# Cross-attention: layer normalisation one step further ahead, the input turned in mid-step, each layer's bias scaled on its own

### Which function is being tuned?

```python
def _L0_xattn_ref(x, context, Wq, Wk, Wv, Wo, bo):   # 8 heads; L1: the same with 16
    q = (x @ Wq).reshape(B, Sq, h, d).transpose(0, 2, 1, 3)
    k = (context @ Wk).reshape(B, -1, h, d).transpose(0, 2, 1, 3)
    v = (context @ Wv).reshape(B, -1, h, d).transpose(0, 2, 1, 3)
    attn = jax.nn.softmax(jnp.einsum('bhid,bhjd->bhij', q, k) * d ** (-0.5), axis=-1)
    out = jnp.einsum('bhij,bhjd->bhid', attn, v)
    return out.transpose(0, 2, 1, 3).reshape(B, Sq, h * d) @ Wo + bo
x = x + _L0_xattn_ref(_layernorm(x, axis=-1), ctx_768, ...)
x = x + _L0_ffn_ref(_layernorm(x, axis=-1), ...)
x = x + _L1_xattn_ref(_layernorm(x, axis=-1), ctx_768, ...)
...
```

### What was edited?

- VectorE makes the statistics of sequence n+2 in step n (it made those of n+1), behind maxima and shifts; the normalised input of n+1 is made at the start of step n from statistics of the step before. It has two buffers by step parity. In the 16-head stage the gathers are one further ahead too.
- TensorE turns the input behind the turned values, into bank 0; ScalarE copies it behind the values' copies. The turned input has two buffers.
- The 16-head stage has its score chunks as 4, 6 and 6 heads instead of 6, 6 and 4.
- Each stage scales its own bias, and ScalarE waits for that one alone.

```diff
+        def ln_apply_one(dve, s, n, u):
+            dve.wait_ge(s.rstd, n + 1)
+            at_least(dve, s.xt_ps, n - 1)
+            dve.tensor_scalar(xn[:, u, :], tile(n), mv[:, u, 0, 0:1], rstd[:, u, 0:1], ALU.subtract, ALU.mult)\
+               .then_inc(s.xn, 1)
...
+            def turn_input(n, u):
+                pe.wait_ge(s.xn, n + 1)
+                at_least(pe, s.shift, (n - 1) * C + 1)
+                pe.transpose(bank[0][:, 384:512], xn[:, u, :], ident[:, :]).then_inc(s.xt_ps, 1)
...
-                if within(n, 0, NB):
-                    pe.wait_ge(s.xn, n + 1)
-                    at_least(pe, s.shift, (n - 1) * C + a.xt_chunk + 1)
-                    pe.transpose(bank[a.xt_chunk][:, 384:512], xn[:, 0, :], ident[:, :]).then_inc(s.xt_ps, 1)
                 if within(n, 0, NB - 2):
                     for c, (h, k) in enumerate(a.product_chunks):
...
                         ins.then_inc(s.v_ps, 1)
+                if within(n, 0, NB):
+                    turn_input(n, u)
...
-            act.wait_ge(const.ybias, 2)
+            act.wait_ge(const.ybias, a.layer + 1)
...
+            def copy_input(n, u):
+                act.wait_ge(s.xt_ps, n + 1)
+                at_least(act, s.s_ps, (n - 1) * C)
+                nc.scalar.copy(xnT[:, u, 0:P], bank[0][:, 384:512]).then_inc(s.xt_sb, 1)
...
             ln_rstd(pool, s, 0, 0, 1)
+            ln_rstd(pool, s, 1, 1, 1)
             if a.layer:
                 gather(2, 0)
+                gather(3, 1)
...
-                if within(n, 0, NB - 1):
-                    ln_rstd(pool, s, n + 1, 1 - u, 1)
-                if a.layer and within(n, 0, NB - 3):
-                    gather(n + 3, 1 - u)
+                if within(n, 0, NB - 2):
+                    ln_rstd(pool, s, n + 2, u, 1)
+                if a.layer and within(n, 0, NB - 4):
+                    gather(n + 4, u)
...
+            dve.wait_ge(a.load, 16 * 5)
+            dve.tensor_scalar(ybias_n[:, a.layer:a.layer + 1], ybias[:, a.layer:a.layer + 1],
+                              1.0 / a.product_chunks[0][1], None, ALU.mult).then_inc(const.ybias, 1)
             arrive(0, 0)
             ln_stats(dve, s, 0, 0, 1)
-            ln_apply(dve, s, 0, 0, 1, s.xt_ps)
-            if a.layer == 0:
-                for b in attn:
-                    dve.wait_ge(b.load, 16 * 5)
...
+            arrive(1, 1)
+            ln_stats(dve, s, 1, 1, 1)
+            ln_apply_one(dve, s, 0, 0)
...
                 if within(n, 0, NB - 1):
-                    arrive(n + 1, 1 - u)
-                    ln_stats(dve, s, n + 1, 1 - u, 1)
+                    ln_apply_one(dve, s, n + 1, 1 - u)
...
-                if within(n, 0, NB - 1):
-                    ln_apply(dve, s, n + 1, 1 - u, 1, s.xt_ps)
+                if a.layer == 0 and isinstance(n, int) and n == FIRST - 2:
+                    dve.wait_ge(loads.x, 16)
+                if within(n, 0, NB - 2):
+                    arrive(n + 2, u)
+                    ln_stats(dve, s, n + 2, u, 1)
...
-                Attention(1, 2, 16, ((0, 6), (6, 6), (12, 4)), ((0, 3), (3, 3), (6, 2)), ((0, 4), (4, 4), (8, 2)))]
+                Attention(1, 2, 16, ((0, 4), (4, 6), (10, 6)), ((0, 3), (3, 3), (6, 2)), ((0, 4), (4, 4), (8, 2)))]
```

More of the change, by code:

```diff
@@ L334, in __init__ @@
                 self.wide = sum(k for _, k in turn_chunks) * P
-                self.xt_chunk = next(c for c, (_, k) in enumerate(score_chunks) if k == 4)
                 self.load = (loads.attn0, loads.attn1)[layer]
@@ L515, in step @@
                         at_least(pe, s.shift, (n - 1) * C + c + 1)
-                        pe.matmul(bank[c][:, 0:k * S2], xnT[:, 0, 0:P],
+                        pe.matmul(bank[c][:, 0:k * S2], xnT[:, u, 0:P],
                                   keys(a, q)[:, u, h:h + k, :].rearrange("p h j -> p (h j)"),
@@ L548, in step @@
                 u, q = j % 2, j // 2
[L549 to L552, removed]
                 if within(n, 0, NB - 2):
@@ L562, in step @@
                           .then_inc(s.v_sb, 1)
+                if within(n, 0, NB):
+                    copy_input(n, u)
                 if within(n, 0, NB - 2):
@@ L629, in arrive @@
                     hold(dve, added, m + 1)
+            dve.wait_ge(a.load, 16 * 5)
+            dve.tensor_scalar(ybias_n[:, a.layer:a.layer + 1], ybias[:, a.layer:a.layer + 1],
+                              1.0 / a.product_chunks[0][1], None, ALU.mult).then_inc(const.ybias, 1)
             arrive(0, 0)
             ln_stats(dve, s, 0, 0, 1)
-            ln_apply(dve, s, 0, 0, 1, s.xt_ps)
-            if a.layer == 0:
-                for b in attn:
-                    dve.wait_ge(b.load, 16 * 5)
-                    dve.tensor_scalar(ybias_n[:, b.layer:b.layer + 1], ybias[:, b.layer:b.layer + 1],
-                                      1.0 / b.product_chunks[0][1], None, ALU.mult).then_inc(const.ybias, 1)
+            arrive(1, 1)
+            ln_stats(dve, s, 1, 1, 1)
+            ln_apply_one(dve, s, 0, 0)
             def heads_of(ap):
@@ L643, in step @@
             def step(n, u):
-                if a.layer == 0 and isinstance(n, int) and n == FIRST - 1:
-                    dve.wait_ge(loads.x, 16)
                 if within(n, 0, NB - 1):
-                    arrive(n + 1, 1 - u)
-                    ln_stats(dve, s, n + 1, 1 - u, 1)
+                    ln_apply_one(dve, s, n + 1, 1 - u)
                 if within(n, 0, NB):
```

### What does the profiler show before the change?

The page is one execution under the profiler, slowest core; times in us unless marked ns, Lnnn a source line. Parts: engine busy times, 40 slices in busy tenths (PEclk is TensorE's granted clock), DMA queues, the critical chain, the costliest instruction groups (busy, mean ns, idle before and its releaser), DMA issues.

```text
span 1750.9 us, 26638 instructions
## 1 busy us (share of the span) xinstructions
PE 1342.7 (77%) x7807; PEld 1068.3 (61%) x7808; DVE 898.7 (51%) x2540; ACT 724.1 (41%) x1565; POOL 362.8 (21%) x545
## 2 busy tenths in 40 slices
PE   3898867009989999999977998772399874777679
PEld 3788857006768888888865666561166542555546
DVE  0666766000005667776774567575023335777653
ACT  1666642004425666666631333330133232444331
POOL 1111111760003222222210000223500181222110
PEclk9999985559999999999975899775599855888679
DMA  7000010112310000000030000010111110000001
GB/s 215 30 0 0 0 36 1 51 63 85 108 55 19 13 10 12 12 12 12 10 143 8 6 9 3 1 43 20 39 41 40 32 41 2 1 1 0 0 4 44
DMA packets 56146, 53.51 MB, mean 31 GB/s; under 512 B 12619, under 2 KB 46459, under 8 KB 55355
## 3 DMA queue, kind: packets, MB, share of 16 engines
q1 hardware_dynamic: 49947, 40.22, 7.6%
q0 software_dynamic: 6144, 12.60, 2.3%
HBM read 33.45 MB, written 19.33 MB: 30 GB/s over the span
## 4 chain that ended last, share of the span: by engine, by line
PE 53%; DVE 17%; issue 14%; POOL 10%; ACT 2%; DMA 2%; SPq 2%; DVEq 1%; POOLq 1%; ACTq 0%
PE bank L366 12%; POOL slots_x L1600 5%; DVE sb_top L653 5%; PE bank L1423 4%; PE bank L1879 4%; PE bank L1431 3%; PE bank L1780 3%; PE bank L1770 3%; PE bank L507 3%; PE bank L492 3%; PE bank L516 2%; PE bank L1897 2%; DVE sb_xn L321 2%; PE bank L1280 2%; POOL sb_xall L1613 1%
## 5 line engine op out<-in xcount | busy, mean ns | idle before, releaser
L366 PE MATMUL bank<-sb_ctxT,sb_fold 96*128 (+1 forms) x1536 | 231.6, 302 | 29.5 <-ACT sb_hid L377 19.8
L366 PEld LDWEIGHTS bank<-sb_ctxT,sb_fold 96*128 96x128 f32 x1536 | 215.5, 197 | 32.1 <-ACT sb_hid L377 20.1
L653 DVE TENSOR_REDUCE sb_top<-bank 128x4 f32<-128x308 f32 x160 | 85.8, 536 | 145.9 <-PE bank L516 145.9
L313 POOL TENSOR_TENSOR sb_ve<-sb_mv,sb_epss 128x1 f32<-128x1 f32 (+1 forms) x104 | 20.6, 198 | 574.7 <-DVE sb_mv L308 574.7
L545 ACT ACTIVATE sb_score<-sb_score 128x308 f32<-128x308 f32 x160 | 81.8, 511 | 122.8 <-DVE sb_score L655 122.8
L468 PEld LDWEIGHTS bank<-sb_work 128*128 128x128 f32 x960 | 119.1, 195 | 9.4 <-issue 0.8
L468 PE MATMUL bank<-sb_work 128*128 128x128 f32 x960 | 119.8, 278 | 0.4 <-issue 0.4
L1431 PEld LDWEIGHTS bank<-sb_w,sb_hid 128*128 128x128 f32 x704 | 89.2, 193 | 40.3 <-issue 26.3
L1828 DVE TENSOR_TENSOR sb_silu<-bank,sb_work 128x512 f32<-128x512 f32 x16 | 11.1, 691 | 198.3 <-PE bank L1780 198.3
L1423 PE MATMUL bank<-sb_xall,sb_w 128*128 (+1 forms) x224 | 110.3, 611 | 2.1 <-DVE sb_X L1985 1.2
L1600 POOL DMA_INDIRECT slots_x<-sb_xall,sb_work x96 | 92.4, 962 | 83.5 <-DVE sb_work L1682 29.4
(11 more groups left out here) (247 smaller groups left out, 2761.4 us busy)
## 6 DMA issues: line engine op xcount, KB each, us to landing
slots_x<-sb_w SPq DMA_DIRECT2D x4, 1024.0 KB, 14.6
sb_w<-in_L_w SPq DMA_DIRECT2D x16, 256.0 KB, 3.0
sb_score<-slots_x SPq DMA_DIRECT2D x16, 256.0 KB, 2.8
slots_y<-sb_silu SPq DMA_DIRECT2D x16, 256.0 KB, 2.3
sb_raw<-in_L_w SPq DMA_DIRECT2D x1, 4096.0 KB, 14.4
sb_score<-slots_x SPq DMA_DIRECT2D x39, 64.0 KB, 1.8
slots_y<-sb_silu SPq DMA_DIRECT2D x39, 64.0 KB, 1.6
sb_fold<-in_L_w SPq DMA_DIRECT2D x1, 2048.0 KB, 19.2
```

The lines of the kernel that those rows point to most:

```text
L366: ins = pe.matmul(dst[:, 2 * i * S2:2 * (i + 1) * S2], fold_w[:, (h + i) * P:(h + i + 1) * P], ctxT[:, ds(first_seq * S2, 2 * S2)], start= ...
L653: dve.reduce_max(top[:, h:h + k], heads_of(bank[c][:, 0:k * S2]), AX.X).then_inc(s.top, 1)
```

### What were the times without the change?

| what | value |
|---|---|
| time, median of 3 | 1752.08 us (1750.5 to 1752.94) |
| profiled execution | 1752.6 us, span 1750.9 us |
| busy in the span: PE, DVE, ACT, POOL | 77%, 51%, 41%, 21% |
| PE busy in the 8-head stage, 60 to 100 us | 36.12 us of 40, granted clock 1.00 |
| PE busy in the 16-head stage, 700 to 860 us | 156.02 us of 160, granted clock 1.00 |
| 8-head step: from one turning of the input to the next | 49.87 to 56.15 us |
| 16-head step: normalised input made | 760.95 us and 772.48 us |
| 16-head step: probabilities scaled | 763.07 to 764.51 us |
| VectorE's additions of gathered results in that step | 0.34 and 0.35 us |

### Faster or slower?

The kernel now needs 3.7% less time.

The kernel after takes 1687.44 us (1685.55 to 1689.7, 4 runs) against 1751.65 us before (1750.5 to 1752.94): ratio 0.9634, 95% interval 0.9617 to 0.965, or 64 us less. The forecast was 1703 us with 1694 to 1714. Direction and the places of the gain were right, its size was forecast too small by 15 us.

A forecast was written before the change was run, and what follows sets the result against it. It took TensorE to bound both attention stages. Its terms, 20 + 1 + 18.6 - 1 + 10, gave about 49 us less, 1703 us, with a range of 1694 to 1714 us.

The forecast's parts named there:

- The start: Before the first scores: TensorE's idle 19.77 us goes, about 20 us, and perhaps 1 more as it runs on without pause.
- the bias wait: At the start, VectorE waited for the 16-head stage's weights, holding up ScalarE's copies and TensorE; separate biases save about 20 us.
- an unbroken run of products: At the start, TensorE running on without a pause was to save perhaps 1 us more.
- a wait at the head of each step: 8-head stage: the 0.60 us wait before the input is turned ends, 18.6 us over some 31 steps.
- VectorE's chain and TensorE about level: 8-head stage: the 1.03 us margin of the probabilities is used up, both about 5.7 us a step; 1 us given back.
- The 16-head term: 16-head stage: the wait of 0.33 us goes in each step, about 10 us over 31 steps.
- VectorE's margin would hold: 16-head stage: probabilities have 2.5 us margin; the chain lengthens by some 1.5 us, so it should hold.
- The way to a slower time: Both stages: TensorE waits for probabilities 1 us beyond the margin in 62 steps, +62 us, about 1765 us; slower 0.03.

### Why the prediction named the right places and was 15 us too high

The main cause of the 64 us is that three waits of TensorE went, one at the start and one at the head of each step of both attention stages: 21.2 us, 21.7 us and 15.1 us by the traces, 58 of the 64. The prediction's terms for these were 21, 17.6 and 10. So 9 of the 15 us that it missed lie in what it took a wait in each step to be worth, and 6 lie where it had no term.

**The start was right.** The prediction had 20 us for the bias wait and 1 for an unbroken run of products. ScalarE had held back its first copy until a bias was scaled whose load landed at 38.9 us behind 1.8 MB of the later stage's weights. The first scores moved from 46.95 to 25.78 us. TensorE's first 32 key and value products took 7.56 us in one go, where their two halves, parted by the wait, had taken 4.47 and 4.32 us: 1.2 us less. With only the bias made separately the kernel took 1730.63 us against 1751.31, 20.7 us less, and its steps kept their lengths.

**That a wait at the head of each step goes was right, its size was not.** The prediction took the idle time shown before the turning, 0.60 us in the 8-head step. The step fell by 0.68 us in straight-line code and by 0.77 us on average in the loop. The terms, from starts of matmuls:

- From the first of the ten adding-up matmuls to the next kind of work it was 1.88 us before and is 1.11 us now: 0.77 us, not 0.60. The idle figure is counted from the modelled end of the last matmul, which is drawn 0.28 us long, while such matmuls start every 0.11 us when nothing holds them. The missing 0.17 us is the difference of the two. By the Trainium skill (Perfetto Trace Analysis, section Tensor Engine Instruction) the profiler estimates the end of a matmul from its size rather than observing it; this trace fits that, with 0.28 us durations at 0.11 us spacing.
- Behind a wait the turning held TensorE for 0.17 us before the next product; run on from other work it holds it for 0.11 us. That is 0.06 us, which the prediction did not have.
- Against these, the products ahead of the probabilities' turning grew from 1.05 to 1.14 us and the turning itself from 0.55 to 0.60 us, since the probabilities come late: 0.14 us a step, 4 us over the stage. The prediction called VectorE's chain and TensorE about level and gave back 1 us in all: of a margin of 1.03 us it took 0.60 for the wait and 0.4 for the statistics. Measured, 0.83 went (the 0.77 and 0.06 above), and the statistics lengthened the chain, from the first scores to the scaled probabilities, by 0.26 us (4.70 before, 4.96 now), so the probabilities come late in every step. With the statistics left at the end of VectorE's step the chain takes 4.71 us, 0.20 us of the margin remain, this cost is absent and the step is 5.46 us.
- 0.77 + 0.06 - 0.14 gives 0.69 us, and the straight-line step fell by 0.68.
- In the loop one iteration holds four steps, and before the four had 0.26, 0.07, 0.04 and 0 us more than the straight-line step, 0.09 us on average. After the change all are alike. The prediction read one step and did not see this. In the first step of an iteration the wait and the turning behind it are both longer in the trace of the kernel before (and the eight products behind them take 1.15 us where the others take 1.05):

```profile
145.26 0.32 PE L480 MATMUL bank<-sb_ident,sb_xn 128*128 128x128 f32 x1 [0.69 <-DVE sb_xn L321]
145.50 1.08 PEld L366 LDWEIGHTS bank<-sb_ctxT,sb_fold 96*128 96x128 f32 x8
...
164.39 0.33 PE L480 MATMUL bank<-sb_ident,sb_xn 128*128 128x128 f32 x1 [0.60 <-DVE sb_xn L321]
164.39 0.88 PEld L366 LDWEIGHTS bank<-sb_ctxT,sb_fold 96*128 96x128 f32 x6
```

At 164.39 the next weights load at the moment the turning starts; at 145.26, an iteration's first step, only 0.24 us later. With the turning at the head but the input made a step ahead, this extra is gone too (5.60 us in every step of the loop), so it hangs on the wait and not on the place. Why the first step loses it no run shows.

**The 16-head term was too small for the same reasons.** The prediction had 0.33 us over 31 steps, 10 us. That 0.33 us is the idle time in the first step of a loop iteration; in the straight-line steps it is 0.25 us, and the same 0.17 us more makes it 0.42:

```profile
863.44 0.33 PE L480 MATMUL bank<-sb_ident,sb_xn 128*128 128x128 f32 x1 [0.25 <-DVE sb_xn L321]
```

The step fell by 0.47 us in straight-line code (0.41 from the adding up to the next work, 2.64 to 2.23 us, and 0.05 from the turning) and by 0.56 on average in the loop, 15.1 us between first and last scores. Here the forecast that VectorE's margin would hold was right for the full steps: ready at 710.30 us, wanted at 711.01. It was not right at the stage's end, where TensorE has no products to make and waits for the probabilities before and after the change: the last two intervals between scores grew from 18.26 to 20.99 us (with only the bias and the place of the turning changed 18.98), at a wait of up to 3.37 us. The first interval, which had a wait of 2.48 us for the input, fell from 12.93 to 10.47 us.

**What removes the wait.** The prediction took the whole change as one. Two parts of it each remove the wait alone (each layer's bias is scaled on its own in all four kernels):

| | input normalised behind the shifts, as before | normalised a step ahead |
|---|---|---|
| turned at the head | steps 6.28 to 6.54 and 11.26 to 11.52 us, 1730.63 us | 5.60 and 10.79 us, 1689.69 us |
| turned in mid-step | 5.46 and 10.79 us, 1684.13 us | 5.60 and 10.79 us, 1687.44 us |

Making the input earlier is not needed once it is turned in mid-step. It costs 0.14 us in each 8-head step, as its statistics stand before the sums on VectorE's chain to the probabilities, and 3.1 us between the first and last scores of the 16-head stage (330.59 to 333.65 us), in the first and the last two intervals. The intervals of the two mid-step kernels against the kernel before overlap (0.9599 to 0.9631 and 0.9617 to 0.965); their steps in the traces do not. The new chunk order does nothing that shows in the steps: with the old one the 16-head step is 10.79 us as well, and the one run took 1686.16 us.

**The way to a slower time did not come.** It needed TensorE to lose 1 us in each step to the wait for the probabilities. The full 8-head steps lose 0.14 us to it and the full 16-head ones nothing.

**About 6 us lie outside the three waits and stay open.** The traces have 9 us there, 1.7 in the last step of the 16-head stage and 7.4 behind it. The last step is shorter because its matmuls ran at the full granted clock; before, their clock was 0.62 on average (1.00 now) in the adding up that ends the stage, before and then after:

```profile
897.38 3.89 PE L468 MATMUL bank<-sb_work 128*128 128x128 f32 x20
```

```profile
839.11 2.47 PE L479 MATMUL bank<-sb_work 128*128 128x128 f32 x20
```

The clock fell in this last step in the profiled executions of all four kernels whose score chunks are 6, 6, 4 heads (the kernel before among them), where TensorE waited 2.04 to 2.20 us for its probabilities, and in neither of the two kernels with 4, 6, 6, where it waited 1.94 us. With one execution of each kernel that is no proof that the order decides it.

Behind the 16-head stage the code is unchanged, yet the profiled executions took 849.9 us there before and 842.5 after; with the bias alone 848.3, with the whole change but the turning at the head 846.0, with only the bias and the place of the turning changed 846.0 too, with the whole change but the old chunks 842.3. The largest single piece (windows that begin and end at the same instructions; columns: stretch, its length, then busy us of PE, PEld, DVE, ACT and POOL, each with its instructions, clock, DMA share, GB/s), before and then after:

```profile
1106.30:1272.16 165.86, 88.73 (x438) 66.36 (x437) 84.45 (x330) 40.77 (x77) 56.09 (x69) 0.66 0.09 28
```

```profile
1045.14:1206.30 161.16, 83.44 (x438) 63.41 (x436) 84.46 (x330) 40.48 (x77) 55.99 (x69) 0.70 0.09 29
```

The stretch is 4.7 us shorter. VectorE's work takes the same time, TensorE's 5.3 us less for the same 438 matmuls, at a mean granted clock of 0.70 for 0.66, that is with more of the stretch at 2.4 than at 1.2 GHz. So the same code met the two clock levels at other places. Whether that follows from the change or differs from one execution to the next was not tried: seven executions of the kernel before lie between 1747.04 and 1753.90 us, a spread of 6.9 us. The prediction had nothing for it.

### What carries over to other kernels?

A wait before a matmul is worth more than its idle figure: add the drawn length of the last matmul less the spacing at which such matmuls start, and compare looped steps with straight-line ones, since here the step at the head of an iteration lost up to 0.26 us more to its wait than the others. Before a producer is moved a step ahead, see whether its consumer can simply stand later in the same step: that needed no second buffer here and left VectorE's chain alone. A wait counter shared by two layers ties the first to the load of the second; split it first, as it gave a third of this gain alone.

### What did the runs show of the hardware that was not expected?

- 128x128 float32 matmuls run 0.11 us apart while each is drawn 0.28 us long, so a hold of 0.77 us showed as 0.60 us of idle time.
- In the first step of a loop iteration, and only where its first instruction waited, TensorE lost 0.26 us over a straight-line step, in the 8-head and in the 16-head stage alike (6.54 to 6.28, 11.52 to 11.26 us). Without the wait the loop's end did not show at all (5.60 and 10.79 us throughout).
- The first 16 key and value products take 4.47 us in the kernel before (0.28 us each), and the same products inside the steps 1.05 us for eight (0.13 us each). The granted clock reads 1.00 for the stretch from 0 to 60 us, so that reading alone would not have shown the slow start of TensorE.
- At the end of the 16-head stage twenty 128x128 float32 matmuls took 3.89 us at a granted clock of 0.62 and 2.47 us at 1.00.
